# Node stage of a graph network kernel: x1 added by GpSimd, loads issued by ScalarE, softplus without its absolute value, and blocks closed without a GpSimd drain

### What does this kernel compute?

```python
def _L1_gnn_ref(atom_in_fea, nbr_fea, edge_src, edge_dst, W_full, b_full, bn1_g, bn1_b, bn2_g, bn2_b):
    ...
    nbr_msg = jax.nn.sigmoid(filter_fea) * jax.nn.softplus(core_fea)
    atom_update = jax.ops.segment_sum(nbr_msg, edge_dst, num_segments=atom_in_fea.shape[0])
    return jax.nn.softplus(atom_in_fea + batch_norm(atom_update, bn2_g, bn2_b))
h = jnp.maximum(_layernorm(x, axis=-1), 0.0)
x = x + _L0_gnn_ref(h, src, dst, ...)
h = jnp.maximum(_layernorm(x, axis=-1), 0.0)
x = x + _L1_gnn_ref(h, edge_attr_64, src, dst, ...)
return x
```

### Which lines change?

Seven places where a block is opened get `no_gpsimd_drain=True` (with the loop over the four layers, all blocks but the node stage). In the node stage the loads are issued by ScalarE's queue and the stores stay with SyncE; softplus(z) is z + ln(1 + exp(-z)) with z's second summand held at -40 or above, in place of max(z, 0) + ln(1 + exp(-|z|)); and POOL adds x1.

```diff
-            block = st.enter_context(nc.Block())
+            block = st.enter_context(nc.Block(no_gpsimd_drain=True))
...
+            LOWEST = -40.0
...
             @block.sync
             def _(sp):
-                def load(k, g, s, turn):
-                    used = LAST_P if isinstance(k, int) and k == G - 1 else P
-                    sp.wait_ge(n_ready, ready(k, back=SLOTS))
-                    sp.sem_inc(sp_paced, 1)
-                    sp.dma_start(nodes[0:used, s], node_rows[bass.ds(k * GN, used * NODE_T)].rearrange("(p j) w -> p j w", j=NODE_T)).then_inc(nodes_in[s], 16)
...
-                pipelined(sp, ((7, save), (0, load)), lead=LEAD, slots=SLOTS)
+                pipelined(sp, ((7, save),), lead=LEAD, slots=SLOTS)
...
                 def argument(k, g, s, turn):
                     v.wait_ge(n_normed, at(k))
-                    v.tensor_tensor(halves(n_norm[:, s % OUT_SLOTS]), halves(n_norm[:, s % OUT_SLOTS]), made(k)[:, :, :, D:2 * D], ALU.add).then_inc(n_arg, 1)
+                    v.scalar_tensor_tensor(out=halves(n_norm[:, s % OUT_SLOTS]), in0=made(k)[:, :, :, D:2 * D], scalar=LOWEST,
+                                           in1=halves(n_norm[:, s % OUT_SLOTS]), op0=ALU.max, op1=ALU.add).then_inc(n_arg, 1)
 
                 def finish(k, g, s, turn):
                     v.wait_ge(n_logged, at(k))
-                    v.scalar_tensor_tensor(out=n_soft[:, s % OUT_SLOTS], in0=n_norm[:, s % OUT_SLOTS], scalar=0.0, in1=n_soft[:, s % OUT_SLOTS], op0=ALU.max, op1=ALU.add).then_inc(n_larger, 1)
+                    v.tensor_tensor(n_soft[:, s % OUT_SLOTS], n_norm[:, s % OUT_SLOTS], n_soft[:, s % OUT_SLOTS], ALU.add).then_inc(n_whole, 1)
+
+                pipelined(v, ((5, normalize), (5, argument), (2, take2), (4, variance), (6, finish)), lead=LEAD, slots=SLOTS)
+
+            @block.gpsimd
+            def _(pool):
+                pool.sem_inc(n_ready, SLOTS)
 
                 def add_x1(k, g, s, turn):
-                    v.wait_ge(n_larger, at(k))
-                    v.tensor_tensor(n_soft[:, s % OUT_SLOTS], n_soft[:, s % OUT_SLOTS], nodes[:, s, :, 0:D], ALU.add).then_inc(n_ready, 1)
-
-                pipelined(v, ((5, normalize), (5, argument), (2, take2), (4, variance), (6, finish), (6, add_x1)), lead=LEAD, slots=SLOTS)
+                    pool.wait_ge(n_whole, at(k))
+                    pool.tensor_tensor(n_soft[:, s % OUT_SLOTS], n_soft[:, s % OUT_SLOTS], nodes[:, s, :, 0:D], ALU.add).then_inc(n_ready, 1)
+
+                pipelined(pool, ((6, add_x1),), lead=LEAD, slots=SLOTS)
...
+                def load(k, g, s, turn):
+                    used = LAST_P if isinstance(k, int) and k == G - 1 else P
+                    s_.wait_ge(n_ready, ready(k, back=SLOTS))
+                    s_.dma_start(nodes[0:used, s], node_rows[bass.ds(k * GN, used * NODE_T)].rearrange("(p j) w -> p j w", j=NODE_T)).then_inc(nodes_in[s], 16)
...
                 def softplus(k, g, s, turn):
                     flat = n_soft[:, s % OUT_SLOTS].rearrange("p t f -> p (t f)")
                     s_.wait_ge(n_arg, at(k))
-                    s_.activation(flat, n_norm[:, s % OUT_SLOTS].rearrange("p t f -> p (t f)"), ACT.Abs).then_inc(n_abs, 1)
-                    s_.wait_ge(n_abs, at(k))
-                    s_.activation(flat, flat, ACT.Exp, scale=-1.0).then_inc(n_exped, 1)
+                    s_.activation(flat, n_norm[:, s % OUT_SLOTS].rearrange("p t f -> p (t f)"), ACT.Exp, scale=-1.0).then_inc(n_exped, 1)
                     s_.wait_ge(n_exped, at(k))
                     s_.activation(flat, flat, ACT.Ln, bias=1.0).then_inc(n_logged, 1)
 
-                pipelined(s_, ((2, take), (3, squares), (4, rstd), (5, softplus)), lead=LEAD, slots=SLOTS)
+                pipelined(s_, ((0, load), (2, take), (3, squares), (4, rstd), (5, softplus)), lead=LEAD, slots=SLOTS)
```

More of the change, by code:

```diff
@@ L1648, in build @@
             stored = [sem(st, f"out_stored{s}") for s in range(OUT_SLOTS)]
-            n_in_psum, n_taken, n_taken2, n_out, n_squared, n_summed2, n_log, n_rstd, n_normed, n_arg, n_abs, n_exped, n_logged, \
-                n_larger, n_ready = [
+            n_in_psum, n_taken, n_taken2, n_out, n_squared, n_summed2, n_log, n_rstd, n_normed, n_arg, n_exped, n_logged, \
+                n_whole, n_ready = [
                     sem(st, f"{name}_out") for name in (
                         "n_in_psum", "n_taken", "n_taken2", "n_out", "n_squared", "n_summed2", "n_log", "n_rstd", "n_normed",
-                        "n_arg", "n_abs", "n_exped", "n_logged", "n_larger", "n_ready")]
+                        "n_arg", "n_exped", "n_logged", "n_whole", "n_ready")]
             sp_paced = sem(st, "sp_paced_out")
@@ L1706, in _ @@
             def _(v):
-                for signal in (n_taken2, n_summed2, n_normed, n_arg, n_larger):
+                for signal in (n_taken2, n_summed2, n_normed, n_arg, n_whole):
                     v.sem_inc(signal, AHEAD)
-                v.sem_inc(n_ready, SLOTS)
                 def take2(k, g, s, turn):
@@ L1742, in _ @@
                 s_.preload_act_table_set(ACT_TABLES)
-                for signal in (n_taken, n_squared, n_log, n_rstd, n_abs, n_exped, n_logged):
+                for signal in (n_taken, n_squared, n_log, n_rstd, n_exped, n_logged):
                     s_.sem_inc(signal, AHEAD)
+                def load(k, g, s, turn):
+                    used = LAST_P if isinstance(k, int) and k == G - 1 else P
+                    s_.wait_ge(n_ready, ready(k, back=SLOTS))
+                    s_.dma_start(nodes[0:used, s], node_rows[bass.ds(k * GN, used * NODE_T)].rearrange("(p j) w -> p j w", j=NODE_T)).then_inc(nodes_in[s], 16)
                 def take(k, g, s, turn):
```

### What does the profiler show before the change?

The page is one execution under the profiler, slowest core; times in us unless marked ns, Lnnn a source line. Parts: engine busy times, 40 slices in busy tenths (PEclk is TensorE's granted clock), DMA queues, the critical chain, the costliest instruction groups (busy, mean ns, idle before and its releaser), DMA issues. The chain is left out here.

```text
span 3007.5 us, 37907 instructions
## 1 busy us (share of the span) xinstructions
PE 2098.4 (70%) x10698; PEld 1432.3 (48%) x10698; DVE 2166.8 (72%) x3732; ACT 1256.7 (42%) x2648; POOL 1358.9 (45%) x1405
## 2 busy tenths in 40 slices
PE   2654454499899489898649989939989991110675
PEld 1544444355566255466335557525546661000664
DVE  4766676677786567688467777757868887665797
ACT  0333333344332134344124433314437667663786
POOL 5777777200577400177700067730027765777000
PEclk9766666699776589978569966759989995555998
DMA  2444444111354101155201145402223331222564
GB/s 64 132 117 112 110 114 111 31 47 47 94 142 98 20 32 47 52 147 139 43 14 47 47 103 129 105 14 67 79 75 88 87 80 43 69 73 64 176 199 138
DMA packets 336331, 255.23 MB, mean 85 GB/s; under 512 B 175728, under 2 KB 284591, under 8 KB 336106
## 3 DMA queue, kind: packets, MB, share of 16 engines
q1 hardware_dynamic: 292222, 204.02, 23.0%
q0 software_dynamic: 43904, 48.80, 8.8%
HBM read 132.22 MB, written 124.48 MB: 85 GB/s over the span
## 5 line engine op out<-in xcount | busy, mean ns | idle before, releaser
L1031 POOL DMA_INDIRECT edge<-table,row_of_source x588 | 557.4, 948 | 831.0 <-POOLq L821 652.6
L914 DVE TENSOR_TENSOR_SCAN wide<-keep,wide,banks 64x512 f32<-64x512 uint8 x196 | 249.4, 1273 | 189.1 <-issue 163.2
L970 PE MATMUL banks<-scaled_t,w_heads 128*64 128x512 f32 x784 | 380.5, 608 | 0.0
L1262 POOL DMA_INDIRECT edge<-table,row_of_x x196 | 185.9, 949 | 301.4 <-POOLq L821 240.1
L948 ACT ACTIVATE ring<-wide 128x512 f32<-128x512 f32 x196 | 123.6, 631 | 426.0 <-DVE wide L914 426.0
L1171 ACT ACTIVATE wide<-h_new 64x512 f32<-64x512 f32 x147 | 92.6, 630 | 453.7 <-DVE h_new L1117 453.7
L977 PEld LDWEIGHTS banks<-w_row,ring 128*128 128x128 f32 x1568 | 190.5, 192 | 161.9 <-issue 149.3
L1079 PEld LDWEIGHTS banks<-w_edge_full,wide 128*128 128x128 f32 x1176 | 208.8, 266 | 111.2 <-issue 97.5
L1515 POOL DMA_INDIRECT node_rows<-rows_conv,scatter_row x196 | 210.9, 1076 | 90.9 <-issue 55.1
L1079 PE MATMUL banks<-w_edge_full,wide 128*128 128x72 f32 x1176 | 217.1, 348 | 48.3 <-DVE self_logit L1127 48.3
L1072 PE MATMUL banks<-wide,w_row 128*64 128x512 f32 x294 | 228.5, 873 | 25.9 <-DVE h_new L1117 15.5
(11 more groups left out here) (301 smaller groups left out, 4450.6 us busy)
## 6 DMA issues: line engine op xcount, KB each, us to landing
node_rows<-x_out SPq DMA_DIRECT2D x97, 256.0 KB, 2.9
wide<-node_rows SPq DMA_DIRECT2D x48, 512.0 KB, 3.8
table<-chain_rows SPq DMA_DIRECT2D x147, 136.0 KB, 2.2
table<-rows SPq DMA_DIRECT2D x147, 136.0 KB, 2.3
nodes<-in_x_dram SPq DMA_DIRECT2D x97, 128.0 KB, 2.9
table<-x_out SPq DMA_DIRECT2D x97, 128.0 KB, 2.4
out_dram<-n_soft SPq DMA_DIRECT2D x48, 256.0 KB, 2.2
sources<-src_pad SPq DMA_DIRECT2D x49, 196.0 KB
```

The source lines that it names most:

```text
L914: v.tensor_tensor_scan(out=wide[0:D, bass.ds(g * GE + 1, GE)], data0=keep[:, s], data1=bank[2 + s][0:D], initial=wide[0:D, bass.ds(g * GE, ...
L970: last = t_.matmul(bank[2 + s][0:D], w_heads[:, l, pair], scaled_t[:, s, pair], start=pair == 0, stop=pair == 1)
L1031: pool.indirect_dma_start(out=edge[:, at_tile], out_offset=None, in_=tables[l], in_offset=bass.IndirectOffsetOnAxis(ap=row_of_source[:, at ...
L1262: pool.indirect_dma_start(out=edge[:, tile, 0:D], out_offset=None, in_=tables[l], in_offset=bass.IndirectOffsetOnAxis(ap=row_of_x1[:, tile ...
```

### How fast was the old version?

| what | value |
|---|---|
| median of 3 runs | 3009.43 us |
| profiled execution: its own time, its span | 3009.43 us, 3007.5 us |
| busy share of the span: PE, DVE, ACT, POOL | 70%, 72%, 42%, 45% |
| node stage: its first load, the end of the span | 2785.90 us, 3007.5 us |
| steady interval from one L1722 to the next | 3.96 us (2891.61 to 2895.57) |
| DVE per group, mean of one: L1714, L1718, L1722, L1728, L1732, L1736 | 805, 676, 684, 688, 682, 692 ns |
| ACT per group, mean of one: L1749, L1754, L1758, L1760, L1765, L1767, L1769 | 762, 599, 292, 209, 614, 630, 630 ns |
| L1754 waiting for the store of `n_soft` | 24.5 us in 41 waits, longest 6.5 us |

### Faster or slower?

New time over old: 1.0054, so slower.

The changed kernel takes 3023.98 us (median of 8 runs, 3018.34 to 3029.97), beside 3007.54 us for the kernel before (8 runs, 3005.81 to 3011.78): a ratio of 1.0054, 95% interval 1.0041 to 1.0067. It is slower by about 16 us, or 0.5%. That is the difference of two larger numbers, which the two traces show.

What follows compares the result with a forecast made beforehand. The prediction took the node stage to be bound by full VectorE and, once the add moved to POOL, by the ring through the store. +9.4 us there less 6 for drains gave +3.4, about 3012.5 us, range 2999 to 3026.

Steps and rivals of the forecast that it cites:

- +9.4 us for the node stage: Node stage: longer ring costs +8.7 us over 46 steady groups, and the longer add in the tail +0.7.
- -6 us for the drains: Block boundaries: closing without POOL's drain saves about 5 us before the node stage and 1 us at the others.
- a ring through the store: Node stage: sum with ln, add, store, Square, rstd, normalize, over two groups, with 0.45 us to spare beside full VectorE.
- POOL's add would take 1.4 us and stretch the ring to 8.3 us for two groups: Node stage: add 1.4 us in place of 0.69, handover about 0.1; ring grows 0.8 us, to 4.15 a group.
- the store would still land as it did before: Node stage: ring grows only by add and handover, 0.8 us; store issue 2891.78 to Square 2894.06 taken without change.
- the drain costs 5 us before the node stage and about 1 us in all elsewhere: Block boundaries: of 8.5 us before the node stage, some 3 are landing and barrier, about 5 drain; others 1 us.
- at the other boundaries POOL is done long before: Boundaries other than the one before the node stage: POOL ends early, so dropping drains wins 1 us in all.
- a faster kernel: Whole kernel: 13 other boundaries lose about 1 us each, POOL's add takes 1.2 us, ring costs 4; about 2996 us; faster 0.24.
- 3025 us or more: Node stage: POOL's add held up by VectorE takes 2 us, kernel 3025 us or more; no own chance, slower 0.40.

### Why the measured time fell into the predicted range although two steps missed

The main cause of the measured outcome: moving the node stage's loads from SyncE's queue to ScalarE's cost 33 us with the add on POOL (2990.84 to 3023.98 us) and 38 us with the add on VectorE (2987.28 to 3025.49 us). Against it stand about 20 us won by closing the blocks without the drain of POOL (3009.07 to 2988.87 us, with nothing else changed). The rest of the change is small. The moved add, where the loads stay on SyncE, costs 3.5 us between two medians whose intervals overlap (2987.28 to 2990.84 us); in the traces the node stage is 6.3 us longer with it (221.1 to 227.4 us). The shorter softplus costs or wins nothing that these runs resolve. 33 and 3.5 less 20 make the 16 us that were measured.

The prediction added +9.4 us for the node stage and -6 us for the drains, and said about 3012.5 us (3009.43 and 3.4 make 3012.8), range 2999 to 3026, with slower as the likeliest outcome. The stage lost 35 us in the traces and the drains gave back about 20. Both terms were far too small, and 3023.98 us lies inside the range, near its edge, only because they miss with opposite signs. That is luck: with the loads' term right and the drains' term left at 6 us, the forecast would have been near 3038 us (3009.43 + 35 - 6).

**That a ring through the store stands close behind VectorE, so that taking the add off VectorE and into the ring wins nothing: right.** The squares of a group wait for the store four groups back, and that store waits for the add, the sum with ln and, through normalize, for earlier squares. It was read from a small number, the 0.45 us between the end of rstd and the next normalize in the kernel before. With eight buffers instead of four for the stored tile, and all else as in the changed kernel, the kernel took 2958.12 us (one execution), and the interval between groups fell to 3.34 us, the time of VectorE's five operations. With four, those five operations waited.

**That POOL's add would take 1.4 us and stretch the ring to 8.3 us for two groups: nearly right.** It took 1.27 us, and with the loads on SyncE the ring took 8.13 us, the mean of 20 turns measured between Squares. So this step was worth 3.5 to 6.3 us, where the sum had 9.4. The Trainium skill, page "GPSIMD Engine Reference", section "3.1 Elementwise — side-by-side cycle accounting", has about 2.6 cycles per element at 1.2 GHz for a sum of two inputs, an estimate of 1.11 us for 512 columns before the fixed part; the 1.27 us agree with that.

**That the store would still land as it did before, 2.28 us from its issue to the Square: wrong, and the larger miss.** The sum had no term for the moved loads at all. The store's landing was taken from the kernel before, where SyncE issued each load just behind a store, so that a load had some 3.5 us before the next store. ScalarE issues the load when it comes to it in its own program, right after a softplus, and that was 0.90 us ahead of the store that the ring waits for. The load's 512 KB then fill most of the DMA engines' time: the store's first packets moved 1.8 us after its issue, against 0.8 to 0.9 in the kernel before, and it landed in 3.90 us. Over 17 such stores the median landing is 3.67 us, against 2.19 over 19 with the loads on SyncE. That adds 1.48 us to a turn: 8.13 + 1.48 = 9.61 us for two groups, against 9.62 measured as the mean of 20 turns. With the add on VectorE the load was 0.28 us ahead and the store took 4.50 us; with the load issued behind the squares, 1.28 us and 3.10 us (medians). The landing goes with the distance between load and store, whichever engine adds. Not shown is what holds back the store's first packets, and whether a load as near on the store's own queue would cost the same. The Trainium skill, page "DMA: Bandwidth & Descriptors", section "Issuing engines are not separate DMA queues", says that transfers started by different engines end up on the same 16 DMA engines and interleave; the traces agree, with both queues' packets in the same half microsecond (57 of the store, 27 of the load), and add that the store was served late.

**That the drain costs 5 us before the node stage and about 1 us in all elsewhere: wrong.** It cost 7.0 us there, and 5.3 us at the end of each of the three middle layers' node blocks. Before the node stage, landing and barrier were put at 3 us; without the drain the next block began 1.55 us after POOL's last scatter ended (2766.05 to 2767.60). Elsewhere, the step that failed was "at the other boundaries POOL is done long before", which no row was read for. The trace of the kernel before had it: at the third of these boundaries POOL's last gather starts at 1986.79 us, VectorE's last operation on it ends at 1989.82, POOL's drain ends at 1995.3, and the next block begins only at 1995.56. Where POOL had ended some 20 us before the block, as in the last edge block, nothing could be won: its drain ended at 2482.0 us, and the block lasted until 2493.6.

**The two other outcomes that were named.** One was a faster kernel, by a drain of 1 us at each of 13 other boundaries (there are 14, as the kernel has 16 blocks) and a ring that costs only 4 us. It was half right: the ring cost about that, and the drain was worth more than the sum had it, but at 4 boundaries and 5 to 7 us each. Without the moved loads this would have made the kernel faster: with the loads left on SyncE, the rest of the change takes 2990.84 us, a ratio of 0.9940. The other was 3025 us or more, with POOL's add held up by VectorE to 2 us. The measured time lies close to it, but not for that reason: POOL's 49 adds took 1.28 us at most.

### What carries over to other kernels?

When a change moves a DMA issue to another engine, write down when it goes out relative to the transfers that something waits for: here a 512 KB load issued a microsecond ahead of a 256 KB store made it land 1.5 us later, because the order in SyncE's program, which had kept the two apart, was lost. Where a buffer ring leads through a store's landing, add slots before taking work from the busy engine; here eight slots took the changed kernel from 3023.98 to 2958.12 us, 29 us below the fastest kernel with four (2987.28), while the operation taken from VectorE won nothing as long as the ring had four. For a cost paid at block boundaries, read every boundary for which engine ended last, not only the one beside the change.

### What did the runs show of the hardware?

In the kernel before, a drain of POOL at the end of a block in which it had issued indirect DMAs took 6.9 to 22.5 us (seven boundaries). It ended 2.8 to 8.2 us after the last of these DMAs left POOL, at one boundary 5.5 us after VectorE had finished with their data (1989.82 to 1995.3). In the eight blocks in which POOL issues no indirect DMA it took 0.03 to 0.05 us. It costs only what lies beyond the other engines' work: 5.77 us of idle time on VectorE with it, 0.39 us without.

A sum of VectorE with two inputs in SBUF took longer while POOL's add ran, and the new split met this only once, in the tail. Timeline of the changed kernel (L1737 is POOL's add of x1, L1727 VectorE's sum with ln):

```profile
3014.28 1.26 POOL L1737 TENSOR_TENSOR n_soft<-n_soft,wide 128x512 f32<-128x512 f32 x1 [0.76 <-DVE n_soft L1727]
3014.96 1.13 DVE L1727 TENSOR_TENSOR n_soft<-n_norm_out,n_soft 128x512 f32<-128x512 f32 x1 [0.76 <-ACT n_soft L1773]
```

The sum with ln took 1.13 us instead of 0.68: it began while POOL's add ran, which ended at 3015.54, and ended at 3016.09 itself. POOL's add, which had begun first, kept its 1.26 us. In the steady stretch POOL's add ran beside normalize and the argument, which read one input from PSUM, and neither grew: 1.27 us, 0.69 us and 0.69 us. The Trainium skill, page "SBUF — State Buffer", section "Who interferes with whom", states that a VectorE instruction with two SBUF inputs contends with a GpSimd instruction that reads SBUF; these rows agree.
